# One pass over the scores in three attentions, finer fetches and bias quads, and a deviation taken by GpSimd, in a twelve-layer network on eight cores

## The chip, the cores and the metric

The kernel runs on all 8 cores of one Trainium2 chip. Four cores share each of the two batch entries. Every core works through all twelve layers. The metric is the device time of the slowest core, in microseconds.

## The reference, cut to what matters

The network applies twelve layers in order, each as `x = layernorm(x + f(x))`, to x of 512 tokens of 128 features in each batch entry; the cross layers also read a context of 154 rows. What the change touches:

```python
# l1_attn: 16 heads of 8, self attention, no output projection
o = softmax(q @ k.T / sqrt(8)) @ v                    # 512 x 512 scores a head
# l1_xattn, l2_xattn: 16 heads of 8, q from x, k and v from the context
o = softmax(q @ k.T / sqrt(8) (+ causal mask in l1)) @ v   # 512 x 154 scores a head
# l2_attn: self attention with a relative bias
rel    = clip(pos_k - pos_q, -64, 64) + 64
scores = q @ k.T + take_along_axis(q @ rel_pe.T, rel)      # q already / sqrt(8)
# l1_ffn: six times a local attention (16 heads of 64, windows of 32) and then
mu, var = mean(x), mean((x - mu) ** 2)
xn      = (x - mu) / sqrt(var + 1e-5) * g + b
x       = x + (xn @ W_up * gelu(xn @ W_gate)) @ W2
```

## The kernel before

Tokens are kept in four tiles of 128 (`TILES`). A layer is a row of stages; `core.stage` opens a block in which each engine has its own list of instructions in a fixed order, and engines meet through semaphores. The next stage starts when every engine, SP (which issues DMAs) among them, has come to the end of its list. Loads ordered ahead with `core.fetch` stay in `core.orders` and are issued by SP in the stage that opens next; their users wait for them with `arrived` or `need`.

`split_rows` writes queries and keys as three bf16 parts whose sum is the f32 value, and stores each part in a scratch tensor in HBM. `stack_heads` returns two stacks of 72 rows (9 pairs of parts, `PAIRS`, times 8 features), so that one bf16 product over 72 rows gives a score of f32 precision, and `fetch_heads(side, first, last)`, which orders the DMAs that fill the stacks for a range of heads.

`strip_operands` and `strip_attention` serve l1_attn, l1_xattn and l2_xattn. They make two passes over the scores. In the first, products over strips of 32 rows (L1673) give scores with the queries on the partitions, and VectorE takes the negated row maximum (L1751). TensorE turns the maxima (L1681), VectorE adds them to the queries (L1754), and in the second pass the products (L1691, and the mask again at L1694) give the scores less their maximum with the keys on the partitions. ScalarE takes the exponential (L1738), and TensorE multiplies it with the values (L1703).

`narrow_attention` serves l2_attn. It goes through units of `G` heads by 128 queries, quad of heads by quad. TensorE makes a unit's scores three units ahead (L1494); VectorE adds the bias window and takes the maximum (L1572 to L1578), or `reduce_max` alone where there is no bias; ScalarE takes the exponential with the negated maximum as its bias (L1541); TensorE transposes the result in blocks of 128 (L1503); `spread` (L1468) copies it to SBUF, on ScalarE for `act_copies` of four units and on VectorE for the others; once a quad is there, `head_values` (L1509) multiplies it with the values.

In l2_attn the stages ahead of that are: `split_rows` of queries and keys; `split_rows` of the relative table, during which SP fetches the queries; two short ones; and the bias stage. There 64 products (L2475, unit u is tile u // 16, head u % 16) give each query's product with the relative table, ScalarE and VectorE copy them by turns into `rows` (all heads of two tiles, alternating), SP stores them to HBM (L2521, 32 DMAs), and `of_window` reads them back with a diagonal access pattern (L2510), so that each query has its own window. The first quad's windows are read in the bias stage, those of the other quads in `narrow_attention` (L1480).

`l1_ffn` is one pipelined loop over 24 steps (six depths, four tiles) with three more to drain it. In step s an engine works for four different tiles at once: `a` = s is projected and rotated, `b` and `c` = s - 1 are scored and weighted, `e` = s - 3 passes the feed-forward part. The order on each engine is written out by hand. For tile `e`, TensorE makes the variance (L2090), ScalarE its root (L2177, with a table load for the root ahead of it and one for Gelu behind it, L211), VectorE the reciprocal (L2286), TensorE spreads it over the partitions (L2094), VectorE multiplies (`gain_norm`, L2290), ScalarE shifts (`shift_norm`, L2187) and TensorE projects (`widen`, L2103). For `a`, TensorE projects (L1999), ScalarE squares (`make_square`, L2160), VectorE rotates (L2275 to L2277), and GpSimd adds (L2373) and scales (L2368). For `c`, ScalarE copies the turned probabilities (`copy_probs`, L2197), and TensorE applies them to the values (L2067).

## Time and profile before

| what | us |
| --- | --- |
| median of two timed runs | 1616.7 (1609.91 and 1623.48) |
| the profiled execution's time | 1611.38 |
| its span, on the slowest core (core 7) | 1609.6 |
| spans of the eight cores | 1595.2 to 1609.6 |
| mean granted TensorE clock, share of full speed | 0.778 to 0.790 |
| TensorE, VectorE, ScalarE, GpSimd busy | 1283.1, 803.4, 726.4, 278.2 |

The profile is that of core 7 in one execution. PE is TensorE, PEld its weight loads, DVE VectorE, ACT ScalarE, POOL GpSimd, SPq the issuing of DMAs by SyncE. A line number is that of an instruction in the kernel before. A row of the timeline gives the start, the duration to the end of the last of xcount instructions, what was done, and in brackets the idle time before it with what ended it. Successive instructions on an engine overlap, so that distances from start to start can be shorter than durations.

### The profile page before, as it was taken

Reading aid. Unit: us, or ns where it says so; the run is one execution under the profiler, and the core shown is the slowest. Engines: PE = TensorE matmul, PEld = TensorE weight load, DVE = VectorE, ACT = ScalarE, POOL = GpSimd, SP = SyncE. Lnnn points to the kernel's source line nnn. Section 1 sums busy time; section 2 is a strip of 40 time slices with the busy share of each in tenths; the row PEclk is TensorE's granted clock in tenths of the full one; section 3 lists DMA queues with packets and bytes.
Section 4 is the critical chain, followed back from the end, with each engine's and each line's share of the span. In section 5 each row is a group of like instructions: output and inputs, shape, how many; then the busy total and the mean of one; then the engine's idle time right before and its main releaser. Section 6 shows DMA issues by size and latency. Waiting matters only on the chain. (4 is left out here: it accounts for less than half of the span.)

```text
span 1609.6 us, 30415 instructions; the slowest of 8 cores (1595.2 to 1609.6 us)
## 1 busy us (share of the span) xinstructions
PE 1283.1 (80%) x11796; PEld 828.4 (51%) x11796; DVE 803.4 (50%) x1900; ACT 726.4 (45%) x1346; POOL 278.2 (17%) x198
## 2 busy tenths in 40 slices
PE   4896889979979996788888888887534888968864
PEld 1785656654335423466666666666412445235843
DVE  4432435555422103667777767776234974134342
ACT  3212331122531122567787867787423863314342
POOL 1310000000000003535454545442000000001010
PEclk8775878866975556899999999999755995558895
DMA  2000054000000002343435343422058304000000
GB/s 54 11 1 1 1 181 116 1 1 0 1 1 0 0 0 68 94 135 91 132 84 157 80 138 80 111 77 67 22 152 245 106 1 147 16 0 1 1 1 3
DMA packets 57656, 95.70 MB, mean 59 GB/s; under 512 B 9183, under 2 KB 34777, under 8 KB 56345
## 3 DMA queue, kind: packets, MB, share of 16 engines
q1 hardware_dynamic: 56281, 93.25, 20.8%
q8 instruction: 95, 1.56, 0.4%
q10 hardware_dynamic: 1232, 0.50, 0.2%
q14 instruction: 48, 0.39, 0.1%
HBM read 70.73 MB, written 23.00 MB: 58 GB/s over the span
## 5 line engine op out<-in xcount | busy, mean ns | idle before, releaser
L1738 ACT ACTIVATE prob<-ps 128x512 f32<-128x512 f32 (+1 forms) x128 | 71.7, 595 | 197.2 <-PE ps L1694 99.8
L211 ACT ACT_TABLE_LOAD x105 | 134.7, 1283 | 31.3 <-PEq L146 29.6
L1691 PE MATMUL ps<-q_less_max,k_of_group 32*128 32x512 f32 (+1 forms) x256 | 141.6, 896 | 7.7 <-ACT prob L1738 4.5
L2373 POOL TENSOR_TENSOR rows<-rows,sined 128x1024 f32<-128x1024 f32 x48 | 113.0, 2355 | 185.1 <-DVE sined L2277 185.1
L1673 PE MATMUL ps<-kT,q_of_group 32*128 32x154 f32 (+1 forms) x384 | 127.5, 614 | 14.0 <-PEq L146 12.7
L1751 DVE TENSOR_REDUCE negated<-ps 128x1 f32<-128x512 f32 (+1 forms) x128 | 71.0, 582 | 122.0 <-PE ps L1673 121.7
L1999 PE MATMUL ps<-Wqkv,shifted 128*128 128x512 f32 x192 | 99.0, 640 | 23.6 <-DVE sined L2277 19.3
L1673 PEld LDWEIGHTS ps<-kT,q_of_group 32*128 32x128 f32 x384 | 72.2, 291 | 57.4 <-issue 29.6
L2368 POOL TENSOR_TENSOR rows<-rows,lengths 128x1024 f32<-128x1024 f32 x48 | 91.1, 1901 | 13.7 <-DVE lengths L2251 12.1
L1618 POOL MEMSET values<- 77x1024 f32 (+1 forms) x3 | 3.7, 1234 | 502.6 <-PEq L146 502.6
L2275 DVE TENSOR_TENSOR rows<-ps,table 128x1024 f32<-128x1024 f32 x48 | 58.8, 1225 | 34.7 <-ACT square L2160 34.7
L2160 ACT ACTIVATE square<-ps 128x1024 f32<-128x1024 f32 x48 | 48.8, 1017 | 36.7 <-PE ps L1999 36.7
L2302 DVE TENSOR_REDUCE top<-ps 128x16 f32<-128x1024 f32 x24 | 29.4, 1225 | 71.9 <-PE ps L2044 71.9
L1281 ACT ACTIVATE gated<-ps 128x512 f32<-128x512 f32 x36 | 21.5, 597 | 92.4 <-PE ps L1238 92.4
L1999 PEld LDWEIGHTS ps<-Wqkv,shifted 128*128 128x128 f32 x192 | 34.5, 200 | 54.3 <-issue 28.4
L2103 PE MATMUL ps<-xn,W 128*128 128x128 f32 (+1 forms) x288 | 42.1, 301 | 25.3 <-ACT xn L2187 25.3
L2007 PE MATMUL ps<-Wqkv,shifted 128*128 128x512 f32 x96 | 52.6, 674 | 7.1 <-DVE sined L2277 7.1
L2282 DVE TENSOR_REDUCE lengths<-square 128x16 f32<-128x1024 f32 x48 | 58.0, 1209 | 0.0
L2027 PE MATMUL ps<-work,rows 128*128 128x128 f32 x384 | 54.5, 276 | 3.3 <-ACT queries L2183 2.1
L2067 PE MATMUL ps<-turned,by_window 64*64 64x32 f32 x3072 | 52.0, 222 | 6.0 <-issue 5.3
L2027 PEld LDWEIGHTS ps<-work,rows 128*128 128x128 f32 x384 | 43.7, 141 | 20.9 <-issue 12.1
L2067 PEld LDWEIGHTS ps<-turned,by_window 64*64 64x64 f32 x3072 | 48.9, 137 | 10.6 <-issue 9.5
(558 smaller groups left out, 2769.1 us busy)
## 6 DMA issues: line engine op xcount, KB each, us to landing
by_window<-values_of_tokens SPq DMA_DIRECT2D x48, 512.0 KB, 6.8
values_of_tokens<-values SPq DMA_DIRECT2D x24, 512.0 KB, 3.6
Wqkv<-in_L_ffn_Wqkv SPq DMA_DIRECT2D x6, 1536.0 KB, 10.6
relative<-rows SPq DMA_DIRECT2D x32, 288.0 KB, 5.1
window<-relative SPq DMA_DIRECT2D x16, 512.0 KB, 7.1
Wo<-in_L_ffn_Wo SPq DMA_DIRECT2D x6, 512.0 KB, 8.7
gate<-in_L_ffn_gate SPq DMA_DIRECT2D x9, 256.0 KB, 7.4
up<-in_L_ffn_up SPq DMA_DIRECT2D x9, 256.0 KB, 7.7
```

The costliest lines, as they stand in the source:

```text
L211: self.nc.scalar.activation(self.spare[:, self.tables - 1:self.tables], self.const["cols"][:, 0:1], func)
L1673: mm = nc.tensor.matmul(score(u)[:, w, :], qm[strip(r), g, P * t:P * t + P], kT[strip(r), 0:nk], start=not masked, stop=True, skip_group_c ...
L1691: mm = nc.tensor.matmul(turned(m), km[strip(r), g, first:first + rows], qx[strip(r), g, :], start=True, stop=True)
L1738: nc.scalar.activation(prob[:, m // 4 % 3, r, :], turned(m), ACT.Exp).then_inc(probs_ready, 1)
L1751: nc.vector.reduce_max(nm[:, g, per_unit * a:per_unit * a + per_unit, at], score(u), AX, negate=True).then_inc(max_found, 1)
L1999: mm = nc.tensor.matmul(core.bank(half), xs[:, depth(s) % 2, WIN + P * tile(s):WIN + P * tile(s) + P], Wqkv[:, depth(s) % 2, first:first + ...
L2027: mm = nc.tensor.transpose(core.bank(bank)[:, P * c:P * c + P], rows[:, (2 * u + side) % 4, P * (4 * part + c):P * (4 * part + c) + P], co ...
L2067: mm = nc.tensor.matmul(core.bank(6 + odd)[D64 * low:D64 * low + D64, P * i + WIN * j:P * i + WIN * j + WIN], by_window[half, u % 2, j, D6 ...
L2275: nc.vector.tensor_tensor(out, a, tab(0, 0, D64), ALU.mult)
L2282: nc.vector.reduce_sum(lengths[:, s % 2, kind, :], by_head(square[:, kind, :]), AX).then_inc(summed, 1)
L2368: nc.gpsimd.tensor_tensor(a, a, per_head(lengths[:, u % 2, kind, :]), ALU.mult).then_inc(scaled, 1)
L2373: nc.gpsimd.tensor_tensor(a, a, sined[:, kind, :], ALU.add).then_inc(added, 1)
```

## The change

It has four parts.

1. l1_attn, l1_xattn and l2_xattn use `narrow_attention`. A new `place_values` puts the values into their slots and runs what it is handed on ScalarE and VectorE beside it. l1_attn uses stacks of parts like l2_attn, fetched in three groups of heads (0 to 3, 4 to 7, 8 to 15), with `act_copies=2`. The cross-attentions take two heads a unit (`G = 2`), in f32: the queries of all heads (128 rows) times a copy of the keys in which only one head's rows are kept, with the factor 8 ** -0.5 (`headmask`); ScalarE makes eight of the sixteen copies and VectorE the others. l1_xattn's mask is added by a bf16 product ahead of the scores of tiles 0 and 1.
2. `fetch_heads` orders nine DMAs for either side. Each writes 8 rows that lie 9 partitions apart. It ordered three DMAs of 24 rows for queries, and one of 72 rows for keys. The relative table's rows are laid out to match.
3. l2_attn's bias goes by quads of heads: 64 stores of half the size. `rows` shares its memory with the second buffer of turned probabilities, which is free once quad 2 is stored. The windows of quads 0 and 1 are read in the bias stage, those of quads 2 and 3 later, each after its own stores. The stage no longer waits for the last stores to land. Both sides are fetched in one stage, that of `split_rows` of the relative table.
4. In l1_ffn VectorE adds epsilon to the variance (`keep_variance`), and GpSimd raises it to the power -0.5 (`power`), first in its step. The root, the reciprocal and the table load for the root are gone. `shift_norm` now comes before the second `make_square`.

```diff
@@ -1391,10 +1390,7 @@
 
     def fetch_heads(side, first, last):
         stack, part = stacks[side][:, first:last, :].rearrange("c h n -> c (h n)"), spread[side][:, :, first:last, :].rearrange("i d h n -> i d (h n)")
-        if side:
-            pairs = [(stack, part.rearrange("i d m -> (i d) m").unsqueeze(0).broadcast_to([3, 3 * D8, part.shape[-1]]))]
-        else:
-            pairs = [(stack[3 * D8 * i:3 * D8 * i + 3 * D8], part[i:i + 1].broadcast_to([3, D8, part.shape[-1]])) for i in range(3)]
+        pairs = [(stack[3 * i + j::PAIRS], part[j if side else i]) for i in range(3) for j in range(3)]
         core.fetch(tag(side, first), pairs)
 
     return stacks, fetch_heads, lambda side, first: core.fetched[tag(side, first)]
...
         products(core, by_block(qT, W["w_Q"], core.xT, None, D8 ** -0.5) + by_block(kT, W["w_K"], core.xT)
                  + [plain(v[:, t, :], [(core.xT[:, P * t:P * t + P], W["w_V"])]) for t in range(TILES)])
-        strip_attention(core, S, SELF_KEYS, kT, strip_operands(core, mem, qT, kT, v, False), o)
+        (q, k), fetch_heads, arrived = stack_heads(core, mem, qT, kT)
+        groups = [(0, QUAD), (QUAD, 2 * QUAD), (2 * QUAD, H16)]
+        for first, last in groups:
+            for side in range(2):
+                fetch_heads(side, first, last)
+        values = place_values(core, mem, v)
+        narrow_attention(core, 1, S, SELF_KEYS, lambda h, t: (q[:, h, P * t:P * t + P], k[:, h, :]), values, o,
+                         act_copies=2,
+                         arrived={first // QUAD: [arrived(side, first) for side in range(2)] for first, _ in groups})
         turn_tokens(core, qT, o)
         normalise(core, core.xT, [(core.const["centre"], core.xT), (core.const["centre"], qT)], XBLOCKS)
 
...
         qT, kT, v, o = sb([P, N], "qT"), sb([P, CT], "kT"), sb([KT, KEY_TILES, P], "v"), sb([P, TILES, P], "o")
         products(core, by_block(qT, W["Wq"], core.xT, None, 1.0, vec[:, 0:1]) + by_block(kT, W["Wk"], core.ctx, None, 1.0, vec[:, 1:2], CT)
                  + [plain(v[:, i, :], [(core.ctx[:, KT * i:KT * i + KT], W["Wv"])]) for i in range(KEY_TILES)])
...
+        k = sb([P, H16, CT], "k_heads")
+        G = 2
+
...
+        mask_of = lambda t: (ident, mask[:, t].rearrange("p g k -> p (g k)")) if causal and t < 2 else None
+
+        def expand_by_act(done):
+
...
 
-        operands = strip_operands(core, mem, qT, kT, v, True, bv, narrow_masks)
-        strip_attention(core, SK, XKEYS, kT, operands, o, 2, mask if causal else None, ident)
+        def expand_by_dve(done):
+            for h in range(H16 // 2, H16):
+                core.nc.vector.tensor_scalar(k[:, h, :], kT, core.const["headmask"][:, h:h + 1], None, ALU.mult).then_inc(done, 1)
+
+        values = place_values(core, mem, v, bv, expand_by_act, expand_by_dve)
+        narrow_attention(core, G, SK, XKEYS, lambda h, t: (qT[:, P * t:P * t + P], k[:, h:h + G, :]), values, o, mask_of)
...
                     copy_heads(b, 1)
                 if live(e):
                     square_centre(e)
-                    core.bring_table(ACT.Sqrt)
                 if live(b):
                     copy_heads(b, 2)
                     copy_heads(b, 3)
                 if live(e):
-                    root_std(e)
                     core.bring_table(ACT.Gelu)
+                    shift_norm(e)
                 if live(a):
                     make_square(a, 1)
-                if live(e):
-                    shift_norm(e)
                 if live(c):
                     copy_probs(c, 0)
                     copy_probs(c, 1)
@@ -2281,9 +2147,11 @@
...
+                dve.wait_ge(var_done, u + 1)
+                if u:
+                    dve.wait_ge(spread, u)
+                nc.vector.tensor_scalar(std, small(2)[:, 0:1], eps, None, ALU.add).then_inc(var_kept, 1)
 
             def gain_norm(u):
                 dve.wait_ge(spread, u + 1)
@@ -2326,10 +2194,10 @@
                     sum_probs(c)
                 if live(a):
                     take_rotations(a, 0)
+                if live(e):
+                    keep_variance(e)
                 if live(c):
                     scale_probs(c)
-                if live(e):
-                    invert_std(e)
                 if live(e):
                     gain_norm(e)
                 if live(a):
@@ -2361,6 +2229,10 @@
                     nc.gpsimd.tensor_tensor(table[:, d % 2, side], base[:, side], gains[:, d % 2, side].unsqueeze(1).broadcast_to([P, TILES, 2, D64]), ALU.mult) \
...
 
+            def power(u):
+                pool.wait_ge(var_kept, u + 1)
+                nc.gpsimd.tensor_tensor(std, std, minus_half, ALU.pow).then_inc(std_inverted, 1)
+
...
             for s in range(STEPS + FFN):
                 a, e = s, s - FFN
+                if live(e):
+                    power(e)
                 if live(a):
                     add(a, 0)
...
+            @block.sync
+            def _(sp):
+                def store(quad):
                     for t in range(TILES):
...
+                        copied = QUAD // 2 * (TILES * quad + t + 1)
+                        sp.wait_ge(by_act, copied)
+                        sp.wait_ge(by_dve, copied)
+                        for g in range(STRIPS):
+                            strip, lo = slice(32 * g, 32 * g + 32), P - 32 * (g + 1)
+                            sp.dma_start(scratch.ap()[t].rearrange("(p h c) -> p h c", p=P, h=H16)[strip, QUAD * quad:QUAD * quad + QUAD, lo:lo + WINDOW + 32],
+                                         rows[strip, quad % 2, t, :, lo:lo + WINDOW + 32]).then_inc(stored[quad % 2], 16)
+
+                def back(quad):
+                    sp.wait_ge(*quad_stored(quad))
+                    for t in range(TILES):
+                        sp.dma_start(*of_window(quad, t)).then_inc(early_window[quad][t], 16)
+
+                store(0)
+                store(1)
+                back(0)
+                store(2)
+                back(1)
+                store(3)
 
```

## Rows read from the trace of the kernel before

**Rows 1.** Stages; columns: window, length, busy us of PE, PEld, DVE, ACT, POOL, PEclk, DMA share, GB/s.
```profile
361.40:458.80 97.40, 90.49 (x408) 33.09 (x408) 45.73 (x75) 38.13 (x68) 0.00 (x0) 0.81 0.00 1
477.70:605.30 127.60, 125.05 (x376) 50.14 (x376) 19.96 (x43) 22.19 (x36) 0.00 (x0) 0.50 0.00 0
618.20:1147.30 529.10, 444.24 (x8016) 321.00 (x8016) 370.39 (x576) 376.52 (x670) 230.74 (x148) 0.94 0.37 100
1157.50:1164.10 6.60, 0.00 (x0) 0.00 (x0) 2.59 (x4) 2.36 (x4) 0.00 (x0) 0.62 0.43 119
1164.10:1182.00 17.90, 0.00 (x0) 0.00 (x0) 2.65 (x5) 1.02 (x2) 1.80 (x1) 0.50 0.16 69
1182.00:1233.40 51.40, 21.02 (x64) 9.14 (x65) 18.44 (x52) 14.28 (x33) 0.00 (x0) 0.50 0.83 219
1233.40:1322.60 89.20, 71.59 (x456) 39.31 (x456) 77.15 (x407) 70.08 (x116) 0.00 (x0) 0.92 0.29 88
1341.70:1410.80 69.10, 64.04 (x280) 29.27 (x280) 19.38 (x43) 20.90 (x36) 0.00 (x0) 0.50 0.29 94
```

**Rows 2.** Instructions of two lines, l2_attn; ns min/median/max, first and last start.
```profile
L1541 ACT ACTIVATE prob<-masked,top x64: 721/722/727, 1235.1 to 1313.7; 128x512 f32<-128x512 f32 x64
...
L1468 ACT COPY turned<-ps x48: 562/565/587, 1240.7 to 1315.1; 128x512 f32<-128x512 f32 x48
L1468 DVE COPY turned<-ps x16: 680/681/692, 1242.4 to 1313.5; 128x512 f32<-128x512 f32 x16
```

**Rows 3.** Groups by shape over the whole span; busy us, mean ns, idle before.
```profile
L1751 DVE TENSOR_REDUCE negated<-ps 128x1 f32<-128x512 f32 x64 | 41.1, 686 | 27.8 <-PE ps L1673 27.6
...
L595 ACT ACTIVATE prob<-masked,top 128x154 f32<-128x154 f32 x16 | 6.6, 414 | 4.8 <-DVE top L628 4.8
```

**Rows 4.** Timeline, TensorE in l2_attn's one-pass attention at full clock.
```profile
1248.09 0.60 PE L1503 MATMUL ps<-work,prob 128*128 128x128 f32 x4
...
1248.53 0.38 PE L1494 MATMUL ps<-keys,queries 72*128 72x512 bf16 x1
...
1248.76 0.63 PE L1503 MATMUL ps<-work,prob 128*128 128x128 f32 x4
```

**Rows 5.** Timeline of l2_attn: fetch of queries, first bias product, first score.
```profile
1164.15 2.42 SPq L152 DMA_DIRECT2D queries<-queries_parts  x3
...
1182.04 1.46 PE L2475 MATMUL ps<-rel_stack,queries 72*128 72x384 bf16 x4 [26.24 <-DMA queries<-queries_parts]
...
1233.43 1.01 PE L1494 MATMUL ps<-keys,queries 72*128 72x512 bf16 x2 [17.92 <-PEq L146]
```

**Rows 6.** Timeline, SP: single loads, then the first two stores, then the first 24.
```profile
1342.12 0.42 SPq L152 DMA_DIRECT2D rank<-in_c_rank  x1
1342.58 0.43 SPq L152 DMA_DIRECT2D invrank<-in_c_invrank  x1
...
1185.47 0.83 SPq L2521 DMA_DIRECT2D relative<-rows  x2
...
1185.47 33.14 SPq L2521 DMA_DIRECT2D relative<-rows  x24
```

**Rows 7.** Timeline, TensorE in l0_xattn: scores of 666 columns, then transposes.
```profile
190.39 1.34 PE L551 MATMUL ps<-keys,qT 128*128 128x512 f32 x4
191.57 0.82 PE L560 MATMUL ps<-work,prob 128*128 128x128 f32 x6
```

**Rows 8.** The columns of rows 1, in the first cross-attention (l0_xattn).
```profile
183.00:210.00 27.00, 24.91 (x180) 21.29 (x179) 13.01 (x40) 11.29 (x27) 0.00 (x0) 1.00 0.00 1
```

**Rows 9.** Timeline of one step of l1_ffn.
```profile
828.19 0.45 PE L2094 MATMUL ps<-work,std 128*128 128x128 f32 x2
...
830.67 1.60 PE L2103 MATMUL ps<-xn,W 128*128 128x128 f32 x12 [1.16 <-ACT xn L2187]
...
832.19 1.02 PE L2067 MATMUL ps<-turned,by_window 64*64 64x32 f32 x56
```

**Rows 10.** The page's costliest groups, GpSimd's sum in l1_ffn.
```profile
L2373 POOL TENSOR_TENSOR rows<-rows,sined 128x1024 f32<-128x1024 f32 x48 | 113.0, 2355 | 185.1 <-DVE sined L2277 185.1
```

## What the change does to the time, predicted

> **What bounds the kernel now.** I read the stage table first (busy time of each engine between the barriers that separate the stages), then prices by shape, then the timeline around the places that the edits touch. In the stage table [rows 1] the reader is to see four different limits. The first two-pass attention (97.4 us) and the two cross-attentions (127.6 and 69.1 us) have TensorE busy for 90.5, 125.1 and 64.0 us, while VectorE and ScalarE stand at half or far less: these three are TensorE's. The two cross-attentions also run at a granted clock of 0.50, the lower level, 1.2 GHz, to their end. The one-pass attention (89.2 us) has VectorE at 77.2, ScalarE at 70.1 and TensorE at 71.6: it has no single bound, but moves at VectorE's pace. The bias stage (51.4 us) is the DMA's: share 0.83, every engine under half. The deep local attention (529.1 us, 24 tile steps and 3 to drain, so 19.6 us a step) has nobody full; it is a cycle of waits between engines that work in a fixed order.
>
> **Stage by stage.** Sums are against the profiled execution, 1611.4 us with a span of 1609.6; it lies 5.3 below the median of the two timed runs (1616.7), near their faster one.
>
> *First attention, L1_attn.* It loses both strip passes and gains what the one-pass attention does now, less the relative bias. Per unit (one head, 128 queries): VectorE has one maximum of 512 columns, 0.69 us, and half a copy of a turned block, 0.68/2, in all 1.03; ScalarE an exponential with bias, 0.72, and half a copy, 0.57/2, in all 1.00 [rows 2, 3]; TensorE four transposes, 0.44 from start to start, a 72-row score, 0.23 [rows 4], and its share of the values. That share I take from the same stage: 71.6 us busy over 64 units is 1.12 with overlap counted twice, so the rest is about 0.25, total 0.92. VectorE leads; with small waits I take 1.08 a unit, bounds 0.95 and 1.25 (the pace today with bias work: exponentials from 1235.1 to 1313.7 are 63 intervals of 1.25 [rows 2]). What the one-pass stage has beside its 64 intervals is 89.2 - 64 x 1.25 = 9.3 us for filling and the tail. So 64 x 1.08 + 9.3, and half a microsecond for the start at the lower clock: 79 us against 97.4, -18.
>
> What precedes it grows. Strip operands took 6.8 us beside nothing. Now the split of queries and keys into three parts takes what the same function takes in the later layer, 6.6 us [rows 1]; then the stage that places the values carries SP's orders, 54 DMAs (3 groups of heads, 2 sides, 9 each). A stage ends only when SP has issued all of its orders: the first score of the one-pass attention today waited 17.9 us for the barrier [rows 5], as SP went on with the last stores and three windows until then. An unhindered DMA issue takes 0.43 us and one follows the next after 0.46 to 0.47 [rows 6], so 54 x 0.47 = 25.4. The queries' DMAs of the later layer took 2.42/3 = 0.81 each [rows 5], which is the upper end: 43.7. I take 0.47, since these DMAs have a third of the rows of those and go out while nothing else moves. Their arrival is no term: the first group is needed only after the barrier. From the end of the products that gives 6.6 + 25.4 + 0.6 for the barriers = 32.6 where 6.8 stood: +26. L1_attn in all: +8, from -6 (0.43 an issue, 0.95 a unit) to +26 (0.81).
>
> *Cross-attentions.* Each becomes 32 units of two heads. TensorE per unit: one f32 product of 308 columns. The nearest price is the first cross-attention, which at clock 1.00 passes 512 and 154 columns in 1.18 us, from the start of the scores to that of the transposes [rows 7]: 1.77 ns a column, 0.55 us. Four transposes 0.44, values 0.25 as above, and the mask, bf16 over 308 columns in half of L1's units, 0.14/2 from the score price: 1.3 us. ScalarE: two exponentials of 154 columns at 0.41 and three quarters of a copy at 0.57: 1.25, both durations with overlap, so 1.05 to 1.1 in a row [rows 2, 3]. VectorE: under 0.69 and a quarter of 0.68. So 1.3 a unit: 42 us, with about 10 for start and tail 52. L1_xattn: 127.6 - 52 = -75, one microsecond given back in its operand stage (eight key expansions on each of two engines): -74. L2_xattn, without mask: 69.1 - 51 = -18. Both need the full clock. At the lower level all of TensorE's 1.3 doubles: 85 and 81 us, so -42 and +12; these are the outer bounds, and -78 and -22 the inner ones.
>
> *Does the clock rise there?* Where 128-row f32 products, transposes and values alternate, the trace has it at 1.00 (first cross-attention) [rows 8] and at 0.92 over the whole one-pass attention, its start at the lower level included [rows 1]; what stays at 0.50 is the 32-row strip work of the cross-attentions, and that of L1_attn has 0.81 [rows 1]. The new units are of the first kind. I take full clock. The Trainium skill ("TensorE: Matmul & The Clock Gate", Part 4, PE-mode transpose) says that the full clock doesn't engage for transposes, which don't count as busy in the same way. The one-pass attention, 256 transposes among 456 matmuls, disagrees; by that rule the lower-clock sums above would hold.
>
> *Deep local attention, L1_ffn.* Removed each step: a table load, its dummy and a root on ScalarE; a reciprocal on VectorE. They stood ahead of the spread of the deviation by TensorE, at 828.19 [rows 9]. Then the norm stood on ScalarE behind a square of one microsecond, and TensorE waited 1.16 for it at 830.67 [rows 9]. Now the norm goes ahead of the square: after the spread (0.45), VectorE's product with it (0.29) and the norm itself (0.39) it ends at about 829.4, so TensorE's 12 projections begin 1.2 earlier; that wait goes. Next late are the probability copies, which still follow the square; square and copies, a microsecond each, end at about 831.5 and let the values' product begin there where 832.19 stood [rows 9], 0.7 to 0.75 earlier. So a step falls from 19.6 to 18.85: 23 x 0.75 = -17; bounds -24 (all of 1.16) and 0.
> Added: GpSimd's power over 128x1, which no row shows. It can begin once VectorE has added epsilon, about 826.5, and TensorE wants the spread at 828.19: up to 1.6 us is covered by the long QKV product that runs between. The nearest rows on GpSimd are a sum of two 128x1024 tiles, 2.36 us [rows 10]; a single column should be well below. I take it as covered; lower bound 0. The sum that follows on GpSimd starts later by it, but that engine sat idle 3.8 us before that sum. If power takes p us, every step pays p - 1.6.
>
> *Relative attention, L2_attn.* The bias waited for the queries: their three DMAs went out at 1164.15 and the first product came at 1182.04 [rows 5], at a DMA share of 0.16 [rows 1], which is between two and three of 16 engines. Now nine DMAs a side go out, both sides in one stage: 18 issues, 8.5 to 14.6 us, then the barrier. I take a start near 1179: -3. The Trainium skill ("DMA: Bandwidth & Descriptors", Why a DMA increments its semaphore by 16, How many engines) has an outermost dimension shorter than 16 confine a DMA to that many engines; 3 before fits the 0.16, and by it the new ones would have 8 each, 2.4 MB in about 10 us, so that issuing and not the transfer ends the stage. The bias stage stays the DMA's: the volume is the old one plus one more quad of windows, so its end moves only by the earlier start, -4. The one-pass part no longer meets windows in flight at its start: -1 to -3. In all -8. Bounds: -14, and on the other side the stores. They are 64 of half the size. With an empty queue two went out in 0.83 us, in the filled one 24 took 33.1, 1.38 each [rows 6]. If that price sticks to the DMA and not to its bytes, 32 more cost 40: +32.
>
> **Sum.** 8 - 74 - 18 - 17 - 8 = -109: 1502 us.
>
> **Rivals.**
> (a) *The clock stays low* in the new attentions. For it: cross-attentions are at 0.50 now, and the one-pass stage begins there. Against: [rows 8]. L1_attn then has TensorE at 1.84 a unit, 64 x 0.8 = 50 more; -109 + 50 + 32 + 30 = +3: 1614. Chance 0.07.
> (b) *SP's issue costs 0.81* in L1_attn: +18, 1520. For it: the same kind of fetch cost that. Chance 0.15.
> (c) *Stores priced by the piece:* +40, 1542. For it: a steady 1.38; against: 0.83 for two in an empty queue [rows 6]. Chance 0.08.
> (d) *Slower: power in TensorE's order.* The spread stands between the QKV product and the turned probabilities; a late power blocks all of TensorE there, 24 times, and GpSimd's next sum with it. Without the gain of L1_ffn the rest is -92, so from p = 1.6 + 92/24 = 5.4 us the kernel is slower; at p = 8 it gives 1519 + 154 = 1673. Against: a whole 1024-column sum takes 2.36 [rows 10]. Chance 0.04.
> (e) *The norm's gain is hidden anyway:* the cycle of L1_ffn closes over another engine and the period stays at 19.6: 1519. Chance 0.16, in the range.
>
> **How the numbers follow.** My case, with terms inside their bounds, has 0.5: 1502, 1480 to 1515. From (b), (c) and (e) and their pairs come times up to 1560; beyond it lie (a) and (d), and the best bounds together (1469) are unlikely. Range 1475 to 1558. Two per cent is what a measurement here tells from no change, that is 1584 and 1649. Faster holds all but (a), (d) and some pairs: 0.89; within 0.07; slower 0.04.
>
> **What would show it.** Clock near 1.0 and about 1.3 us between units in both cross-attentions; their stages near 52 us. In L1_attn 54 issues over 25 us with every engine idle, then a 79 us stage. In L1_ffn no wait for the norm at the projections, a period of 18.85, and power under 1.6 us. In L2_attn bias products from 1179 in old time, stores at half the old spacing, no window wait at the start. A low clock, stores over 1 us apart, or a long power would make it wrong.

## The result, and the profile after

The changed kernel takes 1499.5 us in the median of 11 runs, the kernel before 1613.9 in the median of 10; the ratio is 0.9286, with a 95% interval of 0.9268 to 0.9305. The profiled execution took 1497.3 us with a span of 1495.5, again on core 7. In some executions of either kernel the cores of one die ran some per cent longer at a lower granted clock; ratios and profiles are of the other executions. The forecast was 1502. The total is close, in part by luck: l1_attn cost 5 us more than forecast and the two cross-attentions gave 14 more, and the deep layer's gain has another source than the prediction gave it.

The span is 114.1 us shorter. A stage is counted here from the first instruction on its operands to its last product (in the attentions VectorE's, with the inverted sums); core 7, both kernels:

| stretch | before | after | change | forecast |
| --- | --- | --- | --- | --- |
| layers ahead (not changed) | 354.6 | 356.2 | +1.6 | |
| l1_attn, with operands or fetch | 104.2 | 117.1 | +12.9 | +8 |
| its norm, l1_xattn with operands | 146.5 | 65.3 | -81.2 | -74 |
| norm, l1_ffn | 552.3 | 536.2 | -16.1 | -17 |
| l2_attn | 165.0 | 156.8 | -8.2 | -8 |
| its norm, l2_xattn with operands | 88.2 | 63.2 | -25.0 | -18 |
| what follows (not changed) | 198.9 | 200.6 | +1.7 | |

Core 7 of the kernel before is its slowest, above all in these two rows: by the median of the eight cores l1_attn went from 101.8 to 117.1 and the deep layer with its norm from 546.2 to 534.9, which is 15 more and 11 less.

The stage table of the changed kernel, in the columns of [rows 1]. The lines are: SP's fetch for l1_attn, its attention, l1_xattn, the deep layer, l2_attn's fetch, its bias, its attention, l2_xattn.

```profile
362.80:399.20 36.40, 0.00 (x0) 0.00 (x0) 0.97 (x16) 0.15 (x1) 1.80 (x1) 0.50 0.23 64
399.20:473.40 74.20, 67.27 (x456) 39.26 (x456) 61.76 (x103) 59.99 (x100) 0.00 (x0) 0.95 0.01 2
...
491.30:538.70 47.40, 44.58 (x280) 30.03 (x280) 22.63 (x47) 34.30 (x92) 0.00 (x0) 0.96 0.00 1
551.30:1064.00 512.70, 442.50 (x8024) 321.41 (x8025) 369.26 (x576) 337.80 (x600) 243.34 (x172) 0.96 0.38 103
...
1081.40:1096.20 14.80, 0.01 (x1) 0.04 (x2) 2.65 (x5) 1.02 (x2) 0.00 (x0) 0.50 0.45 143
1096.20:1145.60 49.40, 20.99 (x64) 9.14 (x64) 18.44 (x52) 14.27 (x32) 1.80 (x1) 0.50 0.94 274
1145.60:1231.70 86.10, 71.21 (x456) 39.52 (x456) 77.00 (x407) 70.02 (x116) 0.00 (x0) 0.93 0.17 54
...
1249.70:1296.00 46.30, 43.22 (x270) 29.00 (x270) 22.96 (x50) 34.13 (x93) 0.00 (x0) 0.97 0.44 141
```

Beside [rows 1] the reader sees three things. The attentions that took 97.4, 127.6 and 69.1 us take 74.2, 47.4 and 45.2 (the last row reaches 1.1 us beyond the last product), and the clock of the two cross-attentions went from 0.50 to 0.96 and 0.97. There is a new stretch of 36.4 us in which the engines do next to nothing: the fetch ahead of l1_attn. And l2_attn's bias starts after 14.8 us, not 17.9.

Two timelines of the changed kernel show why the first and second of these are as they are. First SP in l1_attn (six rows of nine DMAs, the first and the last are shown) and TensorE's first score there; then TensorE in the middle of l1_xattn.

```profile
362.84 5.94 SPq L151 DMA_DIRECT2D queries<-queries_parts  x9
...
392.60 5.76 SPq L151 DMA_DIRECT2D keys<-keys_parts  x9
...
399.24 1.86 PE L1515 MATMUL ps<-keys,queries 72*128 72x512 bf16 x4 [43.69 <-PEq L145]
...
512.69 0.69 PE L1515 MATMUL ps<-k_heads,qT 128*128 128x308 f32 x2
513.21 0.60 PE L1524 MATMUL ps<-work,prob 128*77 128x128 f32 x4
513.65 0.68 PE L1515 MATMUL ps<-k_heads,qT 128*128 128x308 f32 x2
...
516.87 1.06 PE L1530 MATMUL ps<-turned,values 77*32 77x512 f32 x8
```

SP issued for 35.5 us from 362.84, 0.66 a DMA, and TensorE's bracket names the barrier: 43.7 us idle. In l1_xattn a unit without mask or values takes 0.96 us from score to score (512.69 to 513.65), 0.52 for the score and 0.44 for the transposes; with its share of values (the last row: 1.06 a block, two blocks for eight units) and of the mask that makes 1.29.

### The profile page after: what moved, and what is told of

Read it like the earlier page. It is cut to its first block and busy times, and to the rows that moved or that the text cites. A ratio compares the mean times of both kernels' runs of the same rounds, so it can differ in the third digit from the quotient of the medians.

```text
span 1495.5 us, 30783 instructions; the slowest of 8 cores (1479.0 to 1495.5 us)
## 1 busy us (share of the span) xinstructions
PE 1159.3 (78%) x11732; PEld 814.6 (54%) x11732; DVE 819.5 (55%) x1944; ACT 733.4 (49%) x1426; POOL 285.6 (19%) x220
## 5 line engine op out<-in xcount | busy, mean ns | idle before, releaser
L1524 PE MATMUL ps<-work,prob 128*128 128x128 f32 (+1 forms) x768 | 121.2, 283 | 16.1 <-ACT prob L1562 8.7
L1524 PEld LDWEIGHTS ps<-work,prob 128*128 128x128 f32 (+1 forms) x768 | 95.3, 148 | 56.6 <-ACT prob L1562 35.9
L1589 DVE TENSOR_REDUCE top<-ps 128x1 f32<-128x512 f32 (+1 forms) x128 | 72.5, 581 | 78.2 <-PE ps L1515 78.1
L1515 PE MATMUL ps<-keys,queries 72*128 72x512 bf16 x128 | 52.2, 417 | 67.6 <-PEq L145 67.6
L1562 ACT ACTIVATE prob<-ps,top 128x154 f32<-128x154 f32 (+1 forms) x192 | 83.3, 494 | 6.7 <-DVE top L1589 6.2
L1492 ACT COPY turned<-ps 128x512 f32<-128x512 f32 (+1 forms) x104 | 60.1, 579 | 20.3 <-PE ps L1524 19.9
L1515 PEld LDWEIGHTS ps<-keys,queries 72*128 72x128 bf16 x128 | 13.1, 104 | 89.6 <-issue 75.4
L1940 PE MATMUL ps<-turned,by_window 64*64 64x32 f32 x3072 | 51.9, 221 | 12.7 <-ACT turned L2066 6.5
L1940 PEld LDWEIGHTS ps<-turned,by_window 64*64 64x64 f32 x3072 | 48.5, 136 | 18.8 <-ACT turned L2066 11.6
```

Of the source, the lines that this page charges most:

```text
L1492: copy(turned[quad % 2][:, h % QUAD:h % QUAD + G, :, P * t:P * t + P], turned_at(i)).then_inc(done, 1)
L1515: mm = nc.tensor.matmul(score(i), lhsT, rhs, start=not mask, stop=True)
L1524: mm = nc.tensor.transpose(turned_at(i)[:, g, k, :], prob[:, i % PR, g, a:a + m], core.const["ident"])
L1562: ins = nc.scalar.activation(prob[:, i % PR, g, :], src[:, g, :], ACT.Exp, bias=top[:, i % PR, g:g + 1])
L1589: nc.vector.reduce_max(best, score(i), AX, negate=True).then_inc(max_found, 1)
L1940: mm = nc.tensor.matmul(core.bank(6 + odd)[D64 * low:D64 * low + D64, P * i + WIN * j:P * i + WIN * j + WIN], by_window[half, u % 2, j, D6 ...
```

## The experiments

Every kernel here ran beside the kernel before on the same chip. The unchanged layers ahead took 335, 343 or 355 us from run to run, so runs are compared by their ratio to before and by stages. Stages tell more. The runs with the cross-attentions in two passes, with l1_attn in two passes, with one group and with the norm put back shared a chip; those with two issuers, rows together and the fetch as before shared another; the changed kernel ran on neither. Five of these seven ratios lie 0.006 to 0.009 above what their stages would give (0.9286 and the stages' difference over 1600); whether that is the chip is not shown. Where a stage's time stands alone, it is the median of the eight cores of the profiled run; the changed kernel's are 117.2 for l1_attn, 63.5 for l1_xattn, 524.4 for l1_ffn, 157.6 for l2_attn and 63.2 for l2_xattn.

**The changed kernel again.**

> The changed kernel itself once more, beside the others on one chip, since chips differ by some 20 us in the layers ahead of the change. All theories: ratio to before 0.9286, the deep layer's step at 18.66 us.

Ratio 0.9306 (0.9259 to 0.9353), the step at 18.7 us, stages as above within 1.3 us. So differences of stages of 2 us and of ratios under 0.005 are not told apart from nothing in what follows; the deep layer, where cores of one run differ by 10 us, needs 5.

**Cross-attentions in two passes.** Their functions and constants as before, the rest as changed.

```diff
-        values = place_values(core, mem, v, bv, expand_by_act, expand_by_dve)
-        narrow_attention(core, G, SK, XKEYS, lambda h, t: (qT[:, P * t:P * t + P], k[:, h:h + G, :]), values, o, mask_of)
+        operands = strip_operands(core, mem, qT, kT, v, True, bv, narrow_masks)
+        strip_attention(core, SK, XKEYS, kT, operands, o, 2, mask if causal else None, ident)
```

> The changed kernel with the two cross-attentions in two passes, as before; everything else as changed. Theory: each part's gain stands in its own stage, and the cross-attentions gave 81 (l1_xattn with its operands) and 25 us (l2_xattn): 1499.5 + 106 = 1605, a ratio to before of 0.994 or so, both stages at a granted clock of 0.50 and about 127 and 69 us long. Rival: the higher clock of the new cross-attentions also helps what follows them (norm, start of the deep layer), so that more than 106 us comes back: 1610 or more, with a longer deep layer than 513 us.

Measured: ratio 1.0034 (1.0007 to 1.0060), so without these two the change is no gain at all. The stage of l1_xattn in this kernel, in the columns of [rows 1]:

```profile
473.20:600.70 127.50, 125.06 (x376) 50.09 (x376) 19.86 (x43) 22.22 (x36) 0.00 (x0) 0.50 0.00 1
```

127.5 us at a clock of 0.50, as before. With their norms the two take 146.2 and 87.8, that is 83 and 25 more than in the changed kernel, 107 in all; the deep layer took 528, within its spread. The ratio asks for 0.0748 x 1600 = 120. The 107 is the theory's; the other 13 is not placed (the changed kernel did not run on this chip), and the rival, which wanted a longer deep layer, is neither shown nor excluded by a difference of 3.5 us there.

**l1_attn in two passes.** `strip_attention` in l1_attn alone.

```diff
-        (q, k), fetch_heads, arrived = stack_heads(core, mem, qT, kT)
-        ...
+        strip_attention(core, S, SELF_KEYS, kT, strip_operands(core, mem, qT, kT, v, False), o)
```

> The changed kernel with l1_attn alone in two passes, as before. Theory: the one-pass form loses in this layer, by SP's issuing ahead of it (36 us) against a stage only 23 us shorter: 1499.5 - 14.6 = 1485, ratio about 0.920. Rival, the prediction's own sum: the layer costs 8, so 1491. Second rival: the gain of the following cross-attention leans on a clock that l1_attn left high; then 1490 or more.

Measured: ratio 0.9202 (0.9184 to 0.9220); l1_attn takes 101.5, l1_xattn 63.1. The theory's number. In this layer the changed form loses 15.7 us, and the next layer's gain does not lean on it (63.1 for 63.5).

**One group of heads.**

```diff
-        groups = [(0, QUAD), (QUAD, 2 * QUAD), (2 * QUAD, H16)]
+        groups = [(0, H16)]
```

> The changed kernel, l1_attn's stacks fetched in one group of 16 heads: 18 DMAs of four times to twice the bytes, not 54. Theory: an issue costs 0.66 us whatever its bytes (as in l2_attn with 16 heads a DMA), so SP ends after 11.9 us and not 35.5, the stage starts 23.6 us earlier: 1476. Rival A: the issue price goes with the bytes: no gain, 1499. Rival B: the 2.4 MB now have to be there before the first score; if they land at the 143 GB/s of the same fetch in l2_attn, that is 16.5 us after the start and 4 us wait: 1480.

Measured: l1_attn takes 96.8, 20.4 less; ratio 0.9219 (0.9184 to 0.9255). SP issued 18 DMAs in 11.8 us, 0.66 each as before although they are two to four times as large, and TensorE then waited for the keys:

```profile
341.85 5.94 SPq L151 DMA_DIRECT2D queries<-queries_parts  x9
...
347.84 5.76 SPq L151 DMA_DIRECT2D keys<-keys_parts  x9
...
358.20 1.87 PE L1515 MATMUL ps<-keys,queries 72*128 72x512 bf16 x4 [23.66 <-DMA keys<-keys_parts]
```

So rival A is out, and rival B's wait is there: 358.20 is 16.4 us after the first issue, 4.6 after the last.

**Only the first group ahead.** The other two groups' DMAs are issued in the attention's own stage.

```diff
-        for first, last in groups:
-            for side in range(2):
-                fetch_heads(side, first, last)
+        for side in range(2):
+            fetch_heads(side, *groups[0])
         values = place_values(core, mem, v)
+        for first, last in groups[1:]:
+            for side in range(2):
+                fetch_heads(side, first, last)
```

> The changed kernel, l1_attn's fetch in the same three groups, but only the first group's 18 DMAs are issued ahead of the attention; the other 36 go out in the attention's own stage. Theory: SP's issuing is what the layer waits for, so the attention starts 23.6 us earlier, and without the wait for all 16 heads (4 us in the run with one group): the layer takes 93 to 94 us where it took 117, and 101 in two passes; 23 us faster than the changed kernel. Rival: the later groups come too late, since 36 issues last 24 us and quad 1 is wanted after 16 units of 1.05, its 18 DMAs after 12 us plus landing; then 97 or more.

Measured: l1_attn takes 94.2, on all eight cores within 0.3; ratio 0.9153 (0.9095 to 0.9212), on the chip where the changed kernel again had 0.9306. The first score comes 13.4 us after the first issue at 363.67, and waits for the keys:

```profile
369.65 5.76 SPq L151 DMA_DIRECT2D keys<-keys_parts  x9
...
377.07 1.87 PE L1515 MATMUL ps<-keys,queries 72*128 72x512 bf16 x4 [20.77 <-DMA keys<-keys_parts]
```

The layer is now 7 us better than in two passes. The 36 late issues cost nothing that shows.

**Two issuers.** Late groups, and ScalarE issues the first group's DMAs for keys.

```diff
+        by_act, core.orders = core.orders[PAIRS:], core.orders[:PAIRS]
-        values = place_values(core, mem, v)
+        values = place_values(core, mem, v, by_act=lambda done: [core.nc.scalar.dma_start(dst, src).then_inc(core.fetched[tag][0], 16) for tag, dst, src in by_act])
```

> The kernel of the run with late groups, where in addition ScalarE issues the first group's nine DMAs for keys while SP issues the nine for queries. Theory: what is left of the wait is issuing, 18 x 0.66 = 11.9 us, and two engines halve it: l1_attn 88 to 89 where late groups took 94.2. Rival: both engines' DMAs go through the same hardware and an issue costs 1.3 on each, or the landing is late by then: 93 to 94.

Measured: l1_attn takes 89.3; ratio 0.9204 (0.9152 to 0.9256). The stage is the theory's. SP's row merges its first group with the next; ScalarE's issues went beside it:

```profile
352.37 14.09 SPq L151 DMA_DIRECT2D queries<-queries_parts  x18
352.39 7.46 ACTq L1644 DMA_DIRECT2D keys<-keys_parts  x9
...
361.54 1.86 PE L1515 MATMUL ps<-keys,queries 72*128 72x512 bf16 x4 [16.58 <-DMA keys<-keys_parts]
```

0.83 an issue on ScalarE, and the first score 9.2 us after the first issue where late groups had 13.4. The ratio has an interval 0.010 wide and does not tell the 5 us from nothing; 28 us less in the stage would give 0.911, so the whole gained less than the stage or the chips differ.

**Rows together.** The same 54 and 18 DMAs, each to 8 adjacent partitions; the relative table's constants are laid out to match.

```diff
-        pairs = [(stack[3 * i + j::PAIRS], part[j if side else i]) for i in range(3) for j in range(3)]
+        pairs = [(stack[D8 * (3 * i + j):D8 * (3 * i + j) + D8], part[j if side else i]) for i in range(3) for j in range(3)]
```

> The changed kernel, each fetch DMA writing 8 adjacent partitions and not 8 that lie 9 apart (the constants for the relative table laid out to match); number, size and source of the DMAs stay. Theory: the price of 0.66 an issue and the landing hang on the DMA having 8 rows, not on where they lie: l1_attn 117, l2_attn 157 to 158, total as the changed kernel. Rival: the spacing is what counts; 8 adjacent partitions land slower, so that the bias products start later than 14.7 us after the fetch, or an issue costs another price than 0.66, which moves l1_attn by 54 times the difference.

Measured: the rival on both counts; l1_attn 103.5 (100 to 107 by core), l2_attn 168.7, ratio 0.9333 (0.9300 to 0.9366). In l2_attn, SP's issues, the first bias product, and the stretch between them:

```profile
1052.39 2.99 SPq L151 DMA_DIRECT2D queries<-queries_parts  x9
1055.42 3.00 SPq L151 DMA_DIRECT2D keys<-keys_parts  x9
```
```profile
1072.71 12.98 PE L2354 MATMUL ps<-rel_stack,queries 72*128 72x384 bf16 x40 [28.82 <-DMA queries<-queries_parts]
```
```profile
1052.40:1072.60 20.20, 0.00 (x0) 0.00 (x0) 2.65 (x5) 1.02 (x2) 1.80 (x1) 0.50 0.52 70
```

An issue costs 0.33 and not 0.66, and the data come slower: 70 GB/s at a DMA share of 0.52, where the changed kernel moved 143 at 0.45, so that the bias starts 20.3 us after the fetch began, not 14.7. It is where the rows lie that counts, in both prices, in opposite directions. The Trainium skill ("SBUF — State Buffer", Door 1: The DMA port swizzle) says that a DMA's bandwidth depends on how many of 16 ports of the memory its partitions reach, and its table puts 8 adjacent partitions on 2 ports and partitions 0, 9, 18 to 63 on 8. The trace agrees in direction: the same bytes by the same number of DMAs at half the rate and the same share. No port shows in a trace.

**The fetch as before** (three DMAs of 24 rows and one of 72), in the changed kernel's three groups.

```diff
-        pairs = [(stack[3 * i + j::PAIRS], part[j if side else i]) for i in range(3) for j in range(3)]
+        if side:
+            pairs = [(stack, part.rearrange("i d m -> (i d) m").unsqueeze(0).broadcast_to([3, 3 * D8, part.shape[-1]]))]
+        else:
+            pairs = [(stack[3 * D8 * i:3 * D8 * i + 3 * D8], part[i:i + 1].broadcast_to([3, D8, part.shape[-1]])) for i in range(3)]
```

> The changed kernel with the fetch as before: three DMAs of 24 rows for queries and one of 72 for keys, in l1_attn's three groups 12 and not 54. Theory: in l1_attn SP's issuing is the price, 12 x 0.81 = 9.7 us and not 35.5, and the first group's 0.6 MB land by then; the layer takes 92 and not 117. In l2_attn the bias waits for the queries 18 us and not 14.7: 161 and not 157.5. In all 21 us faster than the changed kernel, ratio 0.917. Rival: all DMAs of this form go to the same three engines (DMA share 0.16 in the kernel before), 2.4 MB at 70 to 80 GB/s take 30 to 34 us, and the units of the first heads wait for them: l1_attn 105 to 115, ratio 0.925 or more.

Measured: l1_attn 92.3, as the theory says: SP issues 12 DMAs in 10.4 us, and the first score, waiting for the keys, comes 1.4 us after the last of them. l2_attn 167.3, 6 us beyond the theory: the bias came 18.8 us after the fetch, which is 4 of the 10 us that the layer lost. The rest was lost in the bias stage: its first 32 stores took 24.7 us, where the changed kernel's took 18.0, and between 8.6 and 18.6 us of that stage the DMA share was 0.63, where the changed kernel had 0.96. Why is not shown. Ratio 0.9251 (0.9234 to 0.9268), where the two stages alone would give 0.919. So of the fetch of the change, the l2_attn half gains 10 and the l1_attn half loses 25 us against the old form.

**Both issuers.** Two issuers, and in l2_attn too ScalarE issues the keys' nine.

```diff
+                for tag, dst, src in by_act:
+                    nc.scalar.dma_start(dst, src).then_inc(core.fetched[tag][0], 16)
```

> The kernel of the run with two issuers, where in l2_attn too ScalarE issues the nine DMAs for keys, behind its part of splitting the relative table, while SP issues the nine for queries. Theory: l2_attn's bias starts when issuing is done; ScalarE begins 2 us after SP and needs 7.5 us (0.83 each, as in l1_attn), so the bias starts 11.5 to 12 us after the fetch and not 14.7, and l2_attn takes 154 to 155 where it took 157.5; l1_attn stays at 89. In all 31 us faster than the changed kernel, ratio to before 0.911. Rival: the landing of the queries' 1.2 MB ends last; the bias starts no earlier than 14 us after the fetch, l2_attn 157.

Measured: ratio 0.9141 (0.9115 to 0.9166); l1_attn 89.3, l2_attn 157.9. The second is the rival's. l2_attn in this kernel:

```profile
1037.26 5.92 SPq L151 DMA_DIRECT2D queries<-queries_parts  x9
...
1038.41 5.78 ACTq L1357 DMA_DIRECT2D keys<-keys_parts  x9
...
1051.74 12.98 PE L2360 MATMUL ps<-rel_stack,queries 72*128 72x384 bf16 x40 [22.82 <-DMA queries<-queries_parts]
```

Issuing ends at 1044.2, five microseconds earlier than 18 of 0.66 on SP alone would, and the bias starts 14.5 us after the fetch, as before, now with a wait for the queries' DMAs in the bracket where the changed kernel has the barrier. With both sides issued next to each other, the landing of the queries lasts as long as the issuing and the short stage behind it did. This kernel has the lowest ratio of all that ran: 1.6% below the changed one, its interval clear of it, but not clear of those of late groups and two issuers.

**The norm put back behind the square** in the deep layer; power stays, the root's table load stays away.

```diff
                     core.bring_table(ACT.Gelu)
-                    shift_norm(e)
                 if live(a):
                     make_square(a, 1)
+                if live(e):
+                    shift_norm(e)
```

> The changed kernel with the norm of the deep layer put back behind the second square on ScalarE; power on GpSimd and the missing table load stay. Theory: the order made the gain; TensorE waits about 1.1 us for the norm again in each of 24 steps and the step goes back from 18.66 to 19.4 or more: 1499.5 + 17 = 1516. Rival: the removed table load and root on ScalarE made it: the step stays near 18.7, 1500.

Measured: the step is 18.66 us, the same as in the changed kernel; l1_ffn 518.8 in the median, 5.6 less, which is hardly beyond the 5 above; ratio 0.9321 (0.9294 to 0.9348), which is no gain on 0.9286. So nothing was lost: the rival. One step of it:

```profile
810.43 1.98 PE L1872 MATMUL ps<-Wqkv,shifted 128*128 128x512 f32 x4 [0.61 <-DVE sined L2144]
...
812.25 0.38 PE L1967 MATMUL ps<-work,std 128*128 128x128 f32 x2
...
812.45 1.03 ACT L2033 ACTIVATE square<-ps 128x1024 f32<-128x1024 f32 x1 [0.65 <-PE ps L1872]
...
813.37 0.39 ACT L2056 ACTIVATE xn<-hold,vec 128x128 f32<-128x128 f32 x1
...
813.82 1.60 PE L1976 MATMUL ps<-xn,W 128*128 128x128 f32 x12 [0.31 <-ACT xn L2056]
...
815.34 2.07 PE L1940 MATMUL ps<-turned,by_window 64*64 64x32 f32 x128
```

The same step of the changed kernel:

```profile
832.40 1.98 PE L1872 MATMUL ps<-Wqkv,shifted 128*128 128x512 f32 x4 [0.61 <-DVE sined L2143]
832.55 0.55 POOL L2234 TENSOR_TENSOR std<-std,minus_half 128x1 f32<-128x1 f32 x1 [3.89 <-DVE std L2154]
...
834.23 0.39 PE L1967 MATMUL ps<-work,std 128*128 128x128 f32 x2
...
834.97 0.40 ACT L2056 ACTIVATE xn<-hold,vec 128x128 f32<-128x128 f32 x1 [1.19 <-DVE hold L2158]
835.28 1.00 ACT L2033 ACTIVATE square<-ps 128x1024 f32<-128x1024 f32 x1
...
835.43 1.59 PE L1976 MATMUL ps<-xn,W 128*128 128x128 f32 x12
...
837.30 2.07 PE L1940 MATMUL ps<-turned,by_window 64*64 64x32 f32 x128 [0.28 <-ACT turned L2066]
```

From the QKV product to the values' product (L1940) it is 4.91 us in the one, 4.90 in the other. With the norm behind, the projections begin 0.36 later and end just when the values' product is wanted; with the norm ahead, the square is 0.86 later and the values' product waits 0.28 for the probability copies. In the step of before of which [rows 9] shows a part, these are the QKV product, the root, the table load behind it and the square:

```profile
826.37 1.98 PE L1999 MATMUL ps<-Wqkv,shifted 128*128 128x512 f32 x4 [0.61 <-DVE sined L2277]
...
827.63 0.28 ACT L2177 ACTIVATE std<-ps,work 128x1 f32<-128x1 f32 x1
827.92 1.28 ACT L211 ACT_TABLE_LOAD   x1
...
829.32 1.01 ACT L2160 ACTIVATE square<-ps 128x1024 f32<-128x1024 f32 x1
```

From 826.37 to the values' product at 832.19 it is 5.82 us. The square began 2.95 after the QKV product; with the norm put back in the changed kernel it is 2.02, since the Gelu table is loaded when the heads are copied and does not wait for the root.

**The order alone,** in the kernel before.

```diff
                     core.bring_table(ACT.Gelu)
+                    shift_norm(e)
                 if live(a):
                     make_square(a, 1)
-                if live(e):
-                    shift_norm(e)
```

> The kernel before with one edit: the norm of the deep layer goes ahead of the second square on ScalarE; the root, its table load and the reciprocal stay. The prediction's step: the order is what counts, TensorE's wait of 1.16 us at the projections goes and the step falls from 19.59 to about 18.85: 17 us faster, ratio 0.989. Rival, after the run with the norm put back: the square starts late because the Gelu table waits for the root, and the order only changes which of the two, norm or square, is late; the step stays within 0.2 of 19.6, ratio 0.997 to 1.003.

Measured: the steady step falls from 19.6 to 19.0, and the ratio is 0.9984 (0.9958 to 1.0010), the deep layer 535 where before has 536.

```profile
853.43 1.98 PE L1999 MATMUL ps<-Wqkv,shifted 128*128 128x512 f32 x4 [0.61 <-DVE sined L2276]
...
856.38 0.39 ACT L2187 ACTIVATE xn<-hold,vec 128x128 f32<-128x128 f32 x1
856.67 1.00 ACT L2160 ACTIVATE square<-ps 128x1024 f32<-128x1024 f32 x1
...
856.82 1.60 PE L2103 MATMUL ps<-xn,W 128*128 128x128 f32 x12 [0.25 <-ACT xn L2187]
...
858.69 1.81 PE L2067 MATMUL ps<-turned,by_window 64*64 64x32 f32 x107 [0.28 <-ACT turned L2197]
```

5.26 us from product to product: the order is worth 0.56 of the steady step in a kernel that has the root, 0.01 in one that has not; the root's removal is worth 0.91 with the norm behind the square, 0.36 with the norm ahead. The two overlap: both give 0.92, the root's removal alone 0.91, the order alone six tenths of it. (With the root go its table load and the reciprocal; no run takes these apart.) Neither theory had 19.0 with a ratio of one: what the steady steps gained, the others gave back.

**Power five times.** Four more powers ahead of the right one, into a tile that nobody reads.

```diff
                 pool.wait_ge(var_kept, u + 1)
+                for j in range(4):
+                    nc.gpsimd.tensor_tensor(more[:, j:j + 1], std, minus_half, ALU.pow)
```

> The changed kernel with four more powers of 0.55 us ahead of the right one on GpSimd, into a tile that nobody reads: 2.2 us more between epsilon and the spread. By the trace after, the power now ends at 833.10 and the spread is due at 834.23, so 1.1 us are covered and 1.1 are paid in each of 24 steps: +26 us. By the prediction's cover of 1.6 less 0.55 it is the same 1.1. Rival: GpSimd's own sum, pushed back by 2.2, is due too and every step pays 2.2: +53. Second rival: TensorE has other work to go on with: under +8.

Measured, from the profiled execution: l1_ffn 544.4, 20 more, the step 19.8, 1.1 more.

```profile
832.79 2.10 POOL L2235 TENSOR_TENSOR more<-std,minus_half 128x1 f32<-128x1 f32 x4 [3.89 <-DVE std L2154]
...
834.85 0.55 POOL L2236 TENSOR_TENSOR std<-std,minus_half 128x1 f32<-128x1 f32 x1
...
835.45 0.49 PE L1967 MATMUL ps<-work,std 128*128 128x128 f32 x2 [0.83 <-POOL std L2236]
```

The spread waits 0.83 for GpSimd. The step is the theory's; the steps at the changes of depth, which wait for other things, paid less, which makes 20 of 26.

## Why the prediction was right, and where it was not

*The clock.* Right: 0.96 and 0.97 over the whole stages, 1.00 once running (500 to 530 us: 195 matmuls, clock 1.00). The sentence of the Trainium skill on transposes ("TensorE: Matmul & The Clock Gate", Part 4, PE-mode transpose), which spoke against it, did not decide here: the clock was 1.00 with four transposes in each unit, beside a score of 0.52 us. What the clock is worth, no run separates. An estimate: TensorE's 44.6 us at 0.96 would be 86 at 0.50, so that of the 80 us of l1_xattn's stage some 40 are the work and some 40 the clock. That it goes with the form of the attention, the run with two passes shows: 0.50 again.

*The cross-attentions.* The unit was right, 1.29 measured for 1.3. The start and tail were mis-sized: 47.4 - 32 x 1.29 = 6.1 us where I took 10, from a stage whose quads end with twice the key tiles. And their operand stage got shorter, 3.8 and 3.4 for 4.4, where I gave back one. That is most of the 7 us that each gained beyond the forecast.

*l1_attn.* The split took 6.6 as forecast. The attention took (74.2 - 9.3) / 64 = 1.01 a unit for 1.08, VectorE's sum of durations less the overlap. The term that was mis-sized is SP's issue: 0.66 for 0.47, ten microseconds over 54. The reason given for 0.47 was fewer rows and an idle machine. Eight adjacent rows are cheap indeed, 0.33 in the run with rows together against 0.78 for 24 in the run with the fetch as before; what the prediction left out is that the rows lie 9 apart, which makes it 0.66. The shorter attention gave back 5 of the ten. The bounds held it.

*l1_ffn.* On core 7 the size was right, 16 for 17; by the median of the cores it is 11. The step that failed is "now the norm goes ahead of the square [...] that wait goes", as the source of the gain. The wait went: the projections begin 3.03 us after the QKV product, where they began 4.30 after it, and the probability copies are next late, as forecast. But the way round made no difference: putting the norm back cost nothing. What is enough for the gain is the edit that I costed at nothing by itself, the root and its table load gone, which stood between the copied heads and the Gelu table, and so ahead of the square. The step fell to 18.66, beyond the forecast 18.85, and 24 steps of 0.93 would be 22; some 6 on core 7, and 11 by the median, came back as single longer steps, most of them next to a change of depth. In the deep layer TensorE's rows show waits put down to "issue", which is nothing that the profile can name: 9.8 us of them before, 15.9 after, 16.7 with the order alone, each on the slowest core. What they are stays open.

*Power.* 0.55 us, at 832.55 in the step above, covered as forecast; with 2.1 more the price came as 1.1 a step, so rival (d)'s mechanism is real. Its point is near the 1.6 us of the prediction: 1.7 by the gap from power's start to the spread in the changed kernel, 1.5 by what the longer power cost.

*l2_attn.* Size right, -8.2. Its parts: the fetch -3.1 for -3, the bias stage -2.0; the attention -3.1, which no longer waits for windows. SP's stores there, the first 32 and the next 16:

```profile
1098.32 17.97 SPq L2392 DMA_DIRECT2D relative<-shared  x32
...
1119.38 11.39 SPq L2392 DMA_DIRECT2D relative<-shared  x16
```

0.56 and 0.71 an issue, where [rows 6] had 1.38 for twice the bytes: rival (c) is out. In the changed kernel issuing did end the fetch's stage, as forecast; the first bias product waited for the barrier:

```profile
1087.42 5.77 SPq L151 DMA_DIRECT2D keys<-keys_parts  x9
...
1096.19 4.32 PE L2354 MATMUL ps<-rel_stack,queries 72*128 72x384 bf16 x13 [23.07 <-PEq L145]
```

What failed is that the transfer would be shorter than the issuing: its estimate for the 2.4 MB was 10 us, and at the 143 GB/s of the stage table they take some 16.5, so that issuing them in 6.9 us (both issuers) gained nothing. When the queries alone would have landed, with the keys held back, no run shows. The rule of the Trainium skill on the number of engines ("DMA: Bandwidth & Descriptors", Why a DMA increments its semaphore by 16, How many engines) has the shares right, 0.45 to 0.52 now and 0.16 with three [rows 1]. The rate does not follow from that number alone: with rows together the share was the same and the queries took 20.3 us. The number of engines is one condition, the spread of the partitions the other.

*Sums.* Some bounds were added up wrongly; none moves the 1502. The best case of l1_attn comes to -3 and not -6 (54 x 0.04 and 64 x 0.13 off the 8), all of 1.16 us over 23 steps to 27 and not 24, and 32 stores at 1.38 to 44 and not 40. The low-clock times of the cross-attentions, 85 and 81, leave out most of the start and tail: 32 x 2.6 and 10 are 93.

## What to carry to other kernels

When a function serves a second place, count its DMAs there: in one layer 18 issues took no longer than the landing, in another 54 made an idle stretch of 36 us. Issuing the first group alone ahead of the consumer got most of it back. A DMA to strided partitions can land twice as fast and cost twice as much to issue; spread rows where the landing ends last, and keep them together, or fewer, where the issuing does. In a hand-written order of waits, run each of two edits without the other before crediting one of them: their gains can overlap.

## What the runs showed of the hardware

The issue of a DMA on SP took 0.33 us to 8 adjacent partitions and 0.66 to 8 that lie 9 apart, whatever the bytes of a row (4, 8 or 16 KB). On ScalarE the same strided DMAs took 0.64 in l2_attn, beside SP's 0.66 at the same time, and 0.83 in l1_attn. GpSimd's power over one column of 128 took 0.55 us, a quarter of its sum over 1024 columns [rows 10]. In l1_xattn the granted clock was 0.50 (1.2 GHz) throughout with strips of 32 rows; with the new units it was 0.50 up to 495, with TensorE busy for 3.6 of the 3.7 us, and 1.00 (2.4 GHz) from 496 to 530.
